# Statistics of two tiles in one bn_stats, B products of two states in one VectorE instruction, and another set of states for GpSimd

### What is the reference?

```python
def _selective_scan(u, dt, A, Bm, Cm, D):
    dA = jnp.exp(dt[..., None] * A)
    dBu = (dt * u)[..., None] * Bm[:, :, None, :]
    def combine(e1, e2):
        a1, b1 = e1
        a2, b2 = e2
        return (a2 * a1, a2 * b1 + b2)
    _, h = jax.lax.associative_scan(combine, (dA, dBu), axis=1)
    y = jnp.einsum('blds,bls->bld', h, Cm)
    return y + u * D
...
x = x + _layernorm(_L0_attn_ref(_layernorm(x, axis=-1), ...), axis=-1)
x = x + _layernorm(_L0_ffn_ref(_layernorm(x, axis=-1), ...), axis=-1)
```

### What was edited?

- bn_stats takes two tiles at once, interleaved, so that its "even" elements are one tile and its "odd" ones the other. The half results are then the statistics of a tile and nothing is left to combine: the six GpSimd operations go, ScalarE reads the sums of squares from bn, and makes the negated mean with one operation more. Only the product for the shift stays on GpSimd.
- The points of log_var, rstd and shift move from step offset -39 to -41; the one of the GpSimd statistics (-43) goes.
- VectorE forms dbu of states t and t + 1 in one instruction of 2048 columns where t is even and neither is GpSimd's: pairs (2,3), (4,5), (8,9), (10,11), (12,13), (14,15), and 7 alone. It does so at the step two ahead of the even one. The ring of dbu has six places.
- GpSimd forms dbu of states 0, 1 and 6 in place of 0, 4 and 7.

The diff, with the declarations of the dropped semaphores left out:

```diff
@@ -24,9 +24,9 @@
 DBU_AHEAD = 2
 FROM_SBUF = 4
 POOL_AHEAD = 4
-POOL_STATES = (0, 4, 7)
+POOL_STATES = (0, 1, 6)
 H_RING = 5
-DBU_RING = 5
+DBU_RING = 6
 PROD_RING = 4
 BC_RING = 4
 PER_GROUP = 2
@@ -60,7 +60,7 @@
     "gate": (47, 1),
 }
 
-POINT_AT = {"stats": (-43, 0), "shift": (-39, 0), "log_var": (-39, 0), "rstd": (-39, 1)}
+POINT_AT = {"log_var": (-41, 0), "rstd": (-41, 1), "shift": (-41, 0)}
 
 MOVED = {
     ("hn", 1): (-22, 0), ("front_tr", 1): (-17, 0), ("ht", 1): (-16, 0), ("conv0", 1): (-12, 0), ("conv1", 1): (-10, 0),
@@ -100,7 +100,7 @@
 
 
 def pool_makes_at(t):
-    return [made for made in (t + POOL_AHEAD, t + POOL_AHEAD - 1)
+    return [made for made in (t + POOL_AHEAD - 1, t + POOL_AHEAD)
             if 0 <= made < STEPS and by_pool(made) and (made == S) == (made != t + POOL_AHEAD)]
 
 
@@ -113,7 +113,7 @@
 
 
 def dve_made(t):
-    return sum(not by_pool(i) for i in range(t + 1))
+    return sum(not by_pool(i) and (i % 2 == 0 or by_pool(i - 1)) for i in range(t + 1))
 
 
 def wait(engine, semaphore, value):
@@ -193,13 +191,10 @@
         o = sb("o", [P, 2, TILES, P])
 
 
-        bn = sb("bn", [P, 16, 6])
-        sum_m2 = sb("sum_m2", [P, 16, 2])
-        dif = sb("dif", [P, 16])
-        dif_w = sb("dif_w", [P, 16])
+        bn = sb("bn", [P, 8, 6])
+        stat = bn[:].rearrange("p k (j c) -> p (k j) c", j=2)
+        mean, square_sum = stat[:, :, 1], stat[:, :, 2]
         neg_mean = sb("neg_mean", [P, 16])
-        sq = sb("sq", [P, 16])
-        var = sb("var", [P, 16])
         lns = sb("lns", [P, 20])
         r = sb("r", [P, STAT_RING, 20])
         shift = sb("shift", [P, STAT_RING, 16])
@@ -305,29 +298,8 @@
             nc.gpsimd.affine_select(out=ident[:], in_=ident[:], compare_op=ALU.not_equal, fill=1.0,
                                     base=0, pattern=[[-1, P]], channel_multiplier=1).then_inc(ident_made, 1)
 
-            def statistics(p):
-                front, attn, mid, last = p, p - 4, p - 5, p - 6
-                for u, semaphore in ((front, bn_front), (attn, bn_attn), (mid, bn_mid), (last, bn_out)):
-                    if 0 <= u < UNITS:
-                        pool.wait_ge(semaphore, u + 1)
-                if p == 0:
-                    pool.wait_ge(consts_made, 1)
-                nc.gpsimd.tensor_tensor(sum_m2[:], bn[:, :, 1:3], bn[:, :, 4:6], ALU.add).then_inc(stat_read, 1)
-                nc.gpsimd.tensor_tensor(dif[:], bn[:, :, 1], bn[:, :, 4], ALU.subtract).then_inc(stat_read, 1)
-                pool.wait_ge(stat_read, 2 * p + 2)
-                nc.gpsimd.tensor_tensor(dif_w[:], dif[:], weight_col[:].to_broadcast([P, 16]),
-                                        ALU.mult).then_inc(dif_made, 1)
-                nc.gpsimd.tensor_tensor(neg_mean[:], sum_m2[:, :, 0], neg_half_col[:].to_broadcast([P, 16]),
-                                        ALU.mult).then_inc(mean_made, 1)
-                pool.wait_ge(dif_made, p + 1)
-                nc.gpsimd.tensor_tensor(sq[:], dif_w[:], dif[:], ALU.mult).then_inc(sq_made, 1)
-                pool.wait_ge(sq_made, p + 1)
-                wait(pool, ln_made, p)
-                nc.gpsimd.tensor_tensor(var[:], sq[:], sum_m2[:, :, 1], ALU.add).then_inc(var_made, 1)
-
             def shift_of(p):
                 pool.wait_ge(rstd_made, p + 1)
-                pool.wait_ge(mean_made, p + 1)
                 nc.gpsimd.tensor_tensor(shift[:, p % STAT_RING], neg_mean[:], r[:, p % STAT_RING, 0:16],
                                         ALU.mult).then_inc(shift_made, 1)
 
@@ -407,11 +376,16 @@
                 nc.scalar.activation(out_, misc[b][:], func, **kw).then_inc(drained[b], 1)
 
             def log_var(p):
-                act.wait_ge(var_made, p + 1)
-                nc.scalar.activation(lns[:, 0:12], var[:, 0:12], ACT.Ln, bias=eps_col[:], scale=1.0 / P)
-                nc.scalar.activation(lns[:, 16:20], var[:, 12:16], ACT.Ln, bias=eps_col[:], scale=1.0 / P)
-                nc.scalar.activation(lns[:, 12:16], var[:, 12:16], ACT.Ln, bias=eps_sq_col[:],
+                front, attn, mid, last = p, p - 4, p - 5, p - 6
+                for u, semaphore in ((front, bn_front), (attn, bn_attn), (mid, bn_mid), (last, bn_out)):
+                    if 0 <= u < UNITS:
+                        act.wait_ge(semaphore, u + 1)
+                wait(act, shift_made, p)
+                nc.scalar.activation(lns[:, 0:12], square_sum[:, 0:12], ACT.Ln, bias=eps_col[:], scale=1.0 / P)
+                nc.scalar.activation(lns[:, 16:20], square_sum[:, 12:16], ACT.Ln, bias=eps_col[:], scale=1.0 / P)
+                nc.scalar.activation(lns[:, 12:16], square_sum[:, 12:16], ACT.Ln, bias=eps_sq_col[:],
                                      scale=(1.0 + EPS) / P).then_inc(ln_made, 1)
+                nc.scalar.activation(neg_mean[:], mean, ACT.Identity, scale=-1.0).then_inc(stat_read, 1)
 
             def rstd(p):
                 act.wait_ge(ln_made, p + 1)
@@ -419,6 +393,7 @@
                 if 0 <= old < UNITS:
                     act.wait_ge(drained[bank_of("outproj", old)], count_of("outproj", old))
                 wait(act, shift_made, old + 1)
+                act.wait_ge(stat_read, p + 1)
                 nc.scalar.activation(r[:, p % STAT_RING], lns[:], ACT.Exp, scale=-0.5).then_inc(rstd_made, 1)
 
             def normalize(dst, src, p, col, semaphore):
@@ -588,17 +563,15 @@
             nc.vector.memset(eps_sq_col[:], EPS * EPS)
             nc.vector.memset(one_col[:], 1.0)
             nc.vector.memset(neg_one_col[:], -1.0)
-            nc.vector.memset(weight_col[:], P / 4.0)
-            nc.vector.memset(neg_half_col[:], -0.5)
             nc.vector.memset(bn[:], 0.0)
             nc.vector.memset(dt_wT[:], 0.0)
             nc.vector.memset(fT[:, 0:1], 0.0).then_inc(consts_made, 1)
             dve.wait_ge(consts_made, 1)
 
             def statistics(src, col, semaphore, p):
-                wait(dve, stat_read, 2 * p)
-                for j in range(TILES):
-                    last = nc.vector.bn_stats(bn[:, col + j, :], src[:, j, :])
+                wait(dve, stat_read, p)
+                for j in range(0, TILES, 2):
+                    last = nc.vector.bn_stats(bn[:, (col + j) // 2, :], src[:, j:j + 2, :].rearrange("p j d -> p d j"))
                 last.then_inc(semaphore, 1)
 
             def front_weights():
@@ -655,14 +628,19 @@
             def make_dbu(t):
                 if not 0 <= t < STEPS or by_pool(t):
                     return
+                if t % 2 and not by_pool(t - 1):
+                    return
+                states = 1 if t % 2 or by_pool(t + 1) else 2
                 bc_ready(dve, t)
                 if t < FROM_SBUF:
                     dve.wait_ge(dtu_made, 1)
                 else:
                     dve.wait_ge(dtu_copied, t // S + 1)
-                wait(dve, scanned, 2 * (t + 1 - DBU_RING))
-                nc.vector.tensor_tensor(dbu[:, t % DBU_RING], dtu[:] if t < FROM_SBUF else dtu_ps[:], b_row(t),
-                                        ALU.mult).then_inc(dbu_dve, 1)
+                wait(dve, scanned, 2 * (t + states - DBU_RING))
+                source = (dtu if t < FROM_SBUF else dtu_ps)[:].unsqueeze(1).to_broadcast([P, states, HALVES, L])
+                slot, row = t % DBU_RING, t % PER_GROUP
+                rows = bc[:, t // PER_GROUP % BC_RING, 0, row:row + states].unsqueeze(2).to_broadcast([P, states, HALVES, L])
+                nc.vector.tensor_tensor(dbu[:, slot:slot + states], source, rows, ALU.mult).then_inc(dbu_dve, 1)
 
             def side_work(t, slot):
                 u = unit_at("gate_y", t, slot)
```

More of the change, by code:

```diff
@@ L157, in mamba_sandwich @@
         neg_one_col = sb("neg_one_col", [P, 1])
-        weight_col = sb("weight_col", [P, 1])
-        neg_half_col = sb("neg_half_col", [P, 1])
         tap_wT = sb("tap_wT", [P, HALVES, TAPS, P])
@@ L224, in mamba_sandwich @@
         bn_front, bn_attn, bn_mid, bn_out = sem("bn_front"), sem("bn_attn"), sem("bn_mid"), sem("bn_out")
-        stat_read, dif_made, mean_made = sem("stat_read"), sem("dif_made"), sem("mean_made")
-        sq_made, var_made = sem("sq_made"), sem("var_made")
-        ln_made, rstd_made, shift_made = sem("ln_made"), sem("rstd_made"), sem("shift_made")
+        stat_read, ln_made, rstd_made, shift_made = sem("stat_read"), sem("ln_made"), sem("rstd_made"), sem("shift_made")
         hn_made, silu_made = sem("hn_made"), sem("silu_made")
@@ L346, in _ @@
                                             ALU.mult).then_inc(dbu_pool, 1)
-                p = unit_at("stats", t)
-                if p is not None:
-                    statistics(p)
                 p = unit_at("shift", t)
```

### What does the profiler show before the change?

One profiled execution on the slowest core, in us unless ns is written; L12 is line 12 of the kernel. 1 busy time (PEld: TensorE's weight loads), 2 busy tenths in 40 slices (PEclk: granted clock), 3 DMA queues, 4 the chain that ended last, 5 costly groups with the idle time before them and its releaser, 6 DMA issues. The chain is left out here.

```text
span 1021.3 us, 9501 instructions
## 1 busy us (share of the span) xinstructions
PE 852.4 (83%) x2387; PEld 396.3 (39%) x2387; DVE 923.8 (90%) x1114; ACT 749.9 (73%) x1230; POOL 913.8 (89%) x555
## 2 busy tenths in 40 slices
PE   6588888889989898989979898997989888787763
PEld 3233434344434344334434344343433434333341
DVE  4689999999999999999999999999999999999921
ACT  5775867777878778787978878787877877673645
POOL 1379999999999999999999999999999999999722
PEclk9889999999999999999999999999999999898877
DMA  2434445344544544445453535344454444545100
GB/s 67 178 127 148 164 154 170 132 166 136 172 140 145 180 153 155 157 135 176 134 178 124 188 133 176 134 168 141 154 171 139 160 141 136 166 136 163 41 22 21
DMA packets 55896, 144.93 MB, mean 142 GB/s; under 512 B 5114, under 2 KB 22562, under 8 KB 55842
## 3 DMA queue, kind: packets, MB, share of 16 engines
q1 hardware_dynamic: 54466, 144.30, 41.7%
q10 hardware_dynamic: 1376, 0.03, 0.1%
HBM read 139.08 MB, written 5.24 MB: 141 GB/s over the span
## 5 line engine op out<-in xcount | busy, mean ns | idle before, releaser
L339 POOL TENSOR_TENSOR prod<-h,bc 128x1024 f32<-128x1024 f32 x256 | 600.4, 2358 | 36.1 <-DVE h L736 35.4
L736 DVE TENSOR_TENSOR_SCAN h<-da,dbu 128x512 f32<-128x512 f32 x512 | 597.6, 1208 | 26.9 <-ACT da L579 26.9
L789 PE MATMUL y_acc<-prod,ident 128*128 128x512 f32 x1024 | 500.4, 621 | 30.2 <-POOL prod L339 29.7
L579 ACT ACTIVATE da<-dt,neg_a 128x512 f32<-128x512 f32 x512 | 349.8, 686 | 222.1 <-DVE h L736 220.6
L789 PEld LDWEIGHTS y_acc<-prod,ident 128*128 128x128 f32 x1024 | 194.7, 198 | 270.8 <-issue 194.3
L664 DVE TENSOR_TENSOR dbu<-dtu_ps,bc 128x1024 f32<-128x1024 f32 x205 | 246.3, 1202 | 2.2 <-issue 2.2
L847 PE MATMUL misc<-hT,tap_wT 128*128 128x512 f32 (+3 forms) x256 | 123.5, 600 | 9.7 <-ACT hT L407 8.8
L345 POOL TENSOR_TENSOR dbu<-dtu,bc 128x1024 f32<-128x1024 f32 x47 | 112.1, 2385 | 0.0
L847 PEld LDWEIGHTS misc<-hT,tap_wT 128*128 128x128 f32 x256 | 47.7, 191 | 75.8 <-issue 53.9
L785 PE MATMUL y_acc<-xz,diag_d 128*128 128x512 f32 x64 | 34.2, 661 | 22.6 <-DVE yg L675 22.6
L824 PE MATMUL misc<-low,dt_wT 128*128 128x512 f32 x64 | 31.1, 608 | 16.1 <-DVE o L697 15.4
(11 more groups left out here) (109 smaller groups left out, 900.7 us busy)
## 6 DMA issues: line engine op xcount, KB each, us to landing
bc<-bc_scratch SPq DMA_DIRECT2D x128, 1024.0 KB, 5.2
xr<-in_L_attn_x SPq DMA_DIRECT2D x16, 256.0 KB, 3.1
out<-o SPq DMA_DIRECT2D x16, 256.0 KB, 5.1
bc_scratch<-low SPq DMA_DIRECT2D x16, 64.0 KB, 4.8
h<-in_L_attn_in_proj_w SPq DMA_DIRECT2D x1, 256.0 KB, 3.6
h<-in_L_attn_out_proj_w SPq DMA_DIRECT2D x1, 128.0 KB
h<-in_L_ffn_W_r SPq DMA_DIRECT2D x1, 64.0 KB
h<-in_L_ffn_W_k SPq DMA_DIRECT2D x1, 64.0 KB
```

What stands on the lines that cost most here:

```text
L339: nc.gpsimd.tensor_tensor(prod[:, t % PROD_RING], h[:, t % H_RING], c_row(t), ALU.mult).then_inc(prod_made, 1)
L579: nc.scalar.activation(da[:, half], dt[:, u % 2, half], ACT.Exp, scale=neg_a[:, half, s:s + 1]).then_inc(da_made, 1)
L736: nc.vector.tensor_tensor_scan(h[:, t % H_RING, half], da[:, half], dbu[:, t % DBU_RING, half], 0.0, ALU.mult, ALU.add).then_inc(scanned, 1)
L789: last = nc.tensor.matmul(y_acc[:, half], ident[:], prod[:, t % PROD_RING, half], start=False, stop=(s == S - 1))
```

### What were the times without the change?

| what | before |
|---|---|
| median of 3 runs | 1022.14 us (1018.6 to 1022.65) |
| the profiled execution's own time / its span | 1023.1 us / 1021.3 us |
| VectorE (DVE) busy | 923.8 us, 90% |
| GpSimd (POOL) busy | 913.8 us, 89% |
| TensorE (PE) busy | 852.4 us, 83% |
| ScalarE (ACT) busy | 749.9 us, 73% |
| granted TensorE clock, share of full | 0.95 |
| one unit in mid-kernel, from a B product of VectorE at 499.06 us to the same one at 557.28 us | 58.2 us |
| GpSimd's six small operations of the statistics (L315 to L326), 22 points | 30.2 us busy; 39.2 us idle ahead of the first |

### Faster or slower?

Run time went up by 6.2%.

The changed kernel takes 1084.45 us (median of 4 runs, 1083.51 to 1085.39), the kernel before on the same chip 1020.45 us: a ratio of 1.0622, 95% interval 1.0601 to 1.0643. It is 64 us slower, and 1084.45 us lies outside the forecast range.

The account below looks back on a forecast made before the run. VectorE, waiting only for ScalarE, was taken to bound the middle: +1.7 - 0.8 = +0.9 us a unit, over 14 units +12.6 us; with -4 us at head and tail, 1022 + 12.6 - 4 = 1031 us, 8 in 10 between 1012 and 1042.

Parts of the forecast that it names:

- VectorE sets the pace: Middle of the kernel: VectorE works all the time except while waiting for ScalarE's exponentials, 10.6 us of 400 us.
- What VectorE saves, 0.8 us a unit: VectorE, each unit: six B products and eight bn_stats fewer, about 0.05 us each, given as 0.3 + 0.5 us.
- the way to 1005 us: Strongest opposing case: waits stay 1.5 us a unit, savings and shorter ends count, 1022 - 13 - 4; faster by over 0.5%: 0.22.
- The order: a wait for ScalarE that grows by 1.7 us a unit: Steps 13 to 15 lose VectorE's products: wait grows about 1.3 us at step 15, 0.4 us behind the SiLU.
- "VectorE never waits for GpSimd there", and no term for TensorE: Middle: GpSimd, as busy, never delays VectorE, so its 1.4 us a unit saved doesn't set the end; TensorE unpriced.
- Head and tail, -4 us for the shorter chain of the statistics: Head and tail: ScalarE reading bn directly replaces six dependent GpSimd operations in the unhidden statistics chain, -4 us.
- The rival, ScalarE's idle stretches absorbing the shift (1005 us): ScalarE's idle elsewhere absorbs the order's shift, waits stay 1.5 us a unit: 1005 us; faster by over 0.5%: 0.22.

### Why was the prediction wrong?

The direction was right and the size was not: the forecast was 1031 us (1012 to 1042), the measured time 1084.45 us. The main cause of the loss is that GpSimd forms the B product of state 1 in place of that of state 4: with these two exchanged, which also parts the joined product of states 4 and 5, and all else as in the change, the kernel took 1021.21 us.

**VectorE sets the pace.** Right for the kernel before, no longer for the changed one. VectorE's work in a unit (one of the 16 sequences, 16 steps long) even fell by 1.3%; what grew was its waits, from 21.6 to 82.3 us of the 800 us from 100 to 900 us. GpSimd's waits for VectorE's scans grew as well, from 13.8 to 82.3 us. In a unit of 62.3 us GpSimd worked without a gap for 36.2 us (503.06 to 539.21 us), with VectorE waiting for it at the end; behind take_v GpSimd then waited for VectorE twice, 3.64 and 2.73 us. The pace passed from one engine to the other.

**What VectorE saves, 0.8 us a unit.** Right within 0.1 us. Its busy time in a unit fell from 56.65 us (58.22 x 778.5 / 800) to 55.9 us (62.34 x 717.5 / 800). Starts show where it comes from: a product of two states costs 2.18 to 2.20 us against 2 x 1.11 or 1.12 us, and the statistics of four tiles 0.66 to 0.69 us in two instructions against 0.76 to 0.78 us in four. The forecast's parts don't quite add up: eight bn_stats at its 0.05 us are 0.4 us, not 0.5, and the way to 1005 us counts the gain over 16 units where the sum takes 14. The Trainium skill's page "VectorE: DVE Perf Modes" gives, in the section on the TRN2 errata, (N + 151) / 0.96 ns for a float32 tensor_tensor of N elements: 1224 ns for 1024 and 2291 ns for 2048. The lengths here, 1202 and 2271 ns, are within 2% of that. By that formula alone a merged pair would save 157 ns, an estimate from the page. The starts here decide: between neighbours that don't wait it is 0.02 to 0.06 us, as an instruction of 1.20 us starts 1.11 us after the one ahead of it.

**The order: a wait for ScalarE that grows by 1.7 us a unit.** The forecast had 1.3 us of it at step 15, as VectorE no longer forms a product in steps 13 to 15, and 0.4 us behind the SiLU. Half right. At step 15 the wait grew from 0.60 to 2.35 us, more than the 1.3 us forecast. Behind the SiLU there was no such growth, as VectorE by then had waited for GpSimd; with the old states put back, where it hadn't, that wait grew from 0.55 to 0.83 us, near the 0.4 us forecast. Over the 800 us the wait for ScalarE is 32.7 us in place of 19.4 us, in units 2.6 us (12.8 units) in place of 1.4 us (13.7 units): +1.1 us.

**"VectorE never waits for GpSimd there", and no term for TensorE.** This is the step that failed. It was nearly true of the kernel before (VectorE waited for GpSimd 2.2 us of 800 us, in four waits), and the forecast carried it over to a kernel in which the order of both engines had changed. It priced only what the change takes off GpSimd (1.4 us a unit), not where the products that GpSimd keeps now stand. Two waits came from almost nothing, 1.9 and 2.0 us a unit:

- VectorE's bn_stats of x1 (bn_mid) waits for GpSimd's addition that makes x1 (x1_add), 24.2 us of 800 us. GpSimd forms the product of state 1 in step 13, 2.4 us long and ahead of x1_add. VectorE comes no sooner than before, counted from its product of step 12 (19.1 us, before 17.5 us); x1_add ends 20.8 us after that point, before 17.2 us. In the kernel before, the margin was 0.3 us, which the timeline shows and the forecast didn't look at. With each product formed singly and the same states this wait is 31.7 us and the kernel takes 1065.01 us; with state 4 in place of 1 it is 1.3 us.
- take_v, where VectorE reads TensorE's output projection, waits for it 25.4 us of 800 us. The product of state 4, back on VectorE and joined with that of 5, stands in step 2 ahead of gate_y, VectorE's reading of the finished y_acc. TensorE waits for gate_y, idle for 3.27 us in place of 1.41 us, and comes back at a granted clock of 0.59 and then 0.50: its next four matmul records take 3.53 us in place of 1.95 us, and everything behind them is 1.6 us late. VectorE has lost the products of steps 3 and 4 that used to cover this path. With three more copies of an earlier matmul in the idle time, and nothing else altered, the clock stayed at 1.0, the four records took 1.95 us, take_v's wait fell to 4.2 us, all of it in units without the copies, and the kernel to 1063.7 us. So about 21 of the 64 us are the clock. The Trainium skill's page "TensorE: Matmul & The Clock Gate", in "HAM oscillation — how this bites in real kernels", describes this for waits on DMA: a long wait between groups of matmuls brings the clock down, and the next group starts cold. The trace agrees, with a wait on VectorE in that place.

The sum then holds: 1.1 + 1.9 + 2.0 - 0.2 (the x1_add wait of before) - 0.8 = 4.0 us a unit, where 62.34 - 58.22 = 4.1 us were measured; over 15 to 16 units 60 to 64 us.

**Head and tail, -4 us for the shorter chain of the statistics.** Nearly right, -3.0 us. From the last scan to the end it is 4.0 us less, to the first scan 1.0 us more. The new statistics alone, with states and products as before, gave 1010.53 us against 1022.01 us, a ratio of 0.99.

**The rival, ScalarE's idle stretches absorbing the shift (1005 us).** It fell. Even with GpSimd's states left at 0, 4 and 7, joining the products cost 6.0 us (1016.5 against 1010.53 us), and the wait for ScalarE was 27.5 us in place of 21.5 us of 800 us. The form of the instruction had no part in it: split into two at the same place, the changed kernel took 1088.37 us. The bunched order costs more than the saved instructions give.

**What stays open.** How much of the loss the x1_add wait holds by itself. It was taken away only along with the change of states; a version with x1_add ahead of the product of state 1 wasn't tried. What is left between the 1063.7 us with TensorE kept busy and the 1021.21 us with state 4 in place of 1 is this wait and the larger one for ScalarE, not told apart.

### What carries over to other kernels?

When work moves between engines that run in lockstep, price not only its length but each producer that now stands behind it: look up in the timeline by how much each consumer missed its producer before, and compare that margin with the shift. "X never waits for Y" is a statement about one order, not about the engines. Where TensorE waits for another engine, ask how long: an idle stretch can come back as a second delay through the clock.

### What did the runs show of the hardware?

- TensorE's clock after an idle stretch ahead of the same four matmul records: after 1.41 us it was 1.00, after 3.27 us it was 0.59 and then 0.50 over 3.5 us. In between, the length of the idle stretch alone didn't decide: with every product formed singly, 2.54 us were followed by records of 1.96 us in one unit and of 3.48 us (clock 0.71) in another. Three repeated matmuls a unit, whose result is simply written again, kept the clock at 1.00 and gained 21 us.
- The lower clock cost nothing where no engine waited. In the kernel before, too, it stood at 0.57 from 529.5 to 533.5 us, behind 2.33 us of idle time of TensorE, and VectorE waited for TensorE nowhere from 100 to 900 us.
- bn_stats over two interleaved tiles, read with a stride of 512 bytes, takes 411 to 425 ns in place of 275 to 279 ns for one tile. The 128 elements more cost 136 to 146 ns, where VectorE's other instructions give 134 ns (1202 less 667 ns for 512 elements more, by four). No run reads two tiles without the stride, so what it costs isn't shown beyond that: by this estimate 12 ns at most.
- A VectorE instruction of 2048 columns from PSUM takes 2271 ns, two of 1024 take 2 x 1202 ns; by starts the difference is 0.02 to 0.06 us only.
